# Token ranks from per-partition counts kept by GpSimd, and sorted rows without pads written at run time, in a graph attention layer with routed experts

## The diff under test

Four things change together.

- Ranks. Before, a rank was a triangular product over the one-hot rows, products with ones for the tiles ahead, and a product that adds the running totals, a 32-bit row that VectorE copied out of PSUM after every block. Now GpSimd keeps, for each of the 128 partitions and 28 pairs, a bf16 count of the tokens so far (`count`), and TensorE sums these over the partitions in products with ones; the first row of each pair's region is a bf16 product of one row.
- Pads. No pads are written once the totals are known. Each pair's region in DRAM has one tile of pads ahead of it, written once in block 1. The last tile of a pair reaches back so that it ends at the pair's last row; its first rows are then pads or rows that the tile before has done already, and these get an out-of-bounds token number by a mask that GpSimd adds (`mask_id`, for the tiles from 33 on). The table has three groups in place of four.
- Layernorm. The addition of epsilon to the variance goes from VectorE to GpSimd (`root`), 48 times.
- Block 15. The four scalings of its context go from GpSimd (`scale`) to VectorE (`scale_last`), and some additions are reordered.

```diff
+GROUPS = [(12, 0, sure(12)), (14, sure(12), sure(14)), (15, sure(14), FFN_TILES)]
 REST = len(GROUPS) - 1
 GROUP_OF = {at: g for g, (_, at, _) in enumerate(GROUPS)}
...
 
 
...
@@ -361,6 +372,10 @@
                     load_x(u + 3)
                 if is_block(u - 1):
                     load_post(u - 1)
+                if u == 1:
+                    sp.dma_start(sorted_tiles.rearrange("(n r) p d -> r p n d", r=ROOM)[FRONT - 1],
+                                 pad_row[:].rearrange("p (a d) -> p a d", a=1).to_broadcast([P, NP, ROW]))\
+                        .then_inc(spare_padded, 16)
 
             sp.wait_ge(clipped, STEPS - CHUNKS)
...
-
-            sp.wait_ge(spare_padded, 16)
+            sp.wait_ge(spare_padded, 16 * 2)
...
-                at = sp.value_load(table[0:1, i, 0:1], min_val=0, max_val=SPARE)
+                at = sp.value_load(table[0:1, i, 0:1], min_val=0, max_val=(STOCK - 1) * P)
                 r = i % XT_RING
                 need(sp, out_stored[r], 16 * (i // XT_RING))
-                sp.dma_start(near[:, xt_at[r]:xt_at[r] + ROW],
-                             sorted_tiles[bass.ds(at, 1)].rearrange("a p d -> (a p) d")).then_inc(xt_loaded[r], 16)
-                if i == PAD_LOAD:
-                    sp.wait_ge(pad_at_ready, 1)
-                for k in SP_PADS[max(2 * (i - PAD_LOAD), 0):max(2 * (i - PAD_LOAD) + 2, 0)]:
-                    pad(k)
+                sp.dma_start(near[:, xt_at[r]:xt_at[r] + ROW], sorted_rows[bass.ds(at, P), :])\
+                    .then_inc(xt_loaded[r], 16)
             for r in range(XT_RING):
                 sp.wait_ge(out_stored[r], 16 * len(range(r, FFN_TILES, XT_RING)))
...
-                to = rank_ps(v)[:, 0:(TILES + 1) * NP].rearrange("p (t n) -> p t n", n=NP)
-                pe.matmul(to[:, 0:TILES, :], tri[:], one_hot[:], start=True, stop=False, skip_group_check=True)
-                pe.matmul(to[:, TILES, :], all_ones[:], one_hot[:, TILES - 1, :], start=False, stop=False,
+                to = rank_ps(v)[:, 0:TILES * NP].rearrange("p (t n) -> p t n", n=NP)
+                pe.matmul(to[:], tri[:], one_hot[:], start=True, stop=False, skip_group_check=True)
+                pe.matmul(to[:], all_ones[0:1, :], first_row[:].to_broadcast([1, TILES, NP]), start=False, stop=False,
                           skip_group_check=True)
-                for t in range(TILES - 1):
-                    pe.matmul(to[:, t + 1:TILES + 1, :], all_ones[:],
-                              one_hot[:, t:t + 1, :].to_broadcast([P, TILES - t, NP]),
-                              start=False, stop=False, skip_group_check=True)
-                if v == 0:
-                    pe.wait_ge(ranks_begun, 1)
-                before = first_rank[0:1] if v == 0 else totals[:, (v - 1) % 2]
-                pe.matmul(to[:], one_row[:], before.to_broadcast([1, TILES + 1, NP]), start=False, stop=True,
+                pe.wait_ge(counted, TILES * (v + 1))
+                pe.matmul(to[:, 0, :], all_ones[:], counts[:, (v + 1) % 2, TILES, :], start=False, stop=False,
+                          skip_group_check=True)
+                pe.matmul(to[:, 1:TILES, :], all_ones[:], counts[:, v % 2, 1:TILES, :], start=False, stop=True,
                           skip_group_check=True).then_inc(rank_filled, 1)
 
             def project(v, tiles=range(TILES)):
...
@@ -523,11 +522,12 @@
 
 
             def columns(g):
-                pe.wait_ge(n_row_ready, g + 1)
+                v = GROUPS[g][0]
+                pe.wait_ge(counted, TILES * (v + 1))
+                pe.wait_ge(ranks_ready, v + 1)
                 need(pe, table_ready, g)
-                if g == 0:
-                    pe.wait_ge(one_hot_ready, 13)
-                ins = pe.matmul(table_ps[g][0:NP, 0:1], n_row[:, g, :], one_row[:, 0:1], start=True, stop=True)
+                ins = pe.matmul(table_ps[g][0:NP, 0:1], counts[:, v % 2, TILES, :], all_ones[:, 0:1],
+                                start=True, stop=True)
                 if g == 0:
                     for k in range(3):
...
@@ -542,9 +542,12 @@
             def lookup(g):
                 n = GROUPS[g][2] - GROUPS[g][1]
                 pe.wait_ge(owner_ready, g + 1)
+                pe.wait_ge(row_of_ready, g + 1)
                 to = table_ps[g][0:1, 16:16 + 4 * n].rearrange("a (k i) -> a k i", k=4)
-                pe.matmul(to[:, 0, :], base_col[:, g:g + 1], owner[:, g, 0:n], start=True, stop=False)
-                pe.matmul(to[:, 0, :], one_row[:, 0:1], count_f[0:1, 0:n], start=False, stop=True)
+                if g == REST:
+                    pe.wait_ge(twice_own_ready, 1)
+                    pe.matmul(twice_ps, all_ones[0:NP, :], twice_own[:, 0:n], start=True, stop=True)
+                pe.matmul(to[:, 0, :], one_column[0:NP, 0, 0:1], row_of[:, g, 0:n], start=True, stop=True)
                 for k in range(3):
                     ins = pe.matmul(to[:, 1 + k, :], offsets[:, k:k + 1], owner[:, g, 0:n], start=True, stop=True)
                 ins.then_inc(table_filled, 1)
...
@@ -858,10 +852,6 @@
                 for t in range(TILES):
                     ins = dve.bn_aggr(l["mv"][:, t, 0:2], l["stats"][:, t, :])
                 ins.then_inc(l["s_mv"], 1)
-                dve.wait_ge(l["s_mv"], v + 1)
-                if v == 0:
-                    dve.wait_ge(ident_ready, 1)
-                dve.tensor_reduce(l["var"][:, :, 0], l["mv"][:, :, 1:3], AXIS.X, ALU.add).then_inc(l["s_var"], 1)
 
             def prepare_bound(half, c):
                 dve.wait_ge(adj_loaded[2 * half + c // 4], 16)
@@ -899,10 +889,18 @@
                 dve.reciprocal(z_inv[:, v % 2].rearrange("p k s a -> p s (k a)"), z_part[:, :, 0:CHUNKS])\
                     .then_inc(z_inverted, 1)
 
+            def scale_last(j):
+                at = (CHUNKS * (BLOCKS - 1) + j) % PARTS
+                pair = ctx_part[:, at:at + 2]
+                dve.wait_ge(z_inverted, BLOCKS)
+                dve.wait_ge(ctx_turned, STEPS)
+                dve.tensor_tensor(pair, pair, z_inv[:, (BLOCKS - 1) % 2, j:j + 2].to_broadcast([P, 2, SQUARES, DH]),
+                                  ALU.mult).then_inc(last_scaled, 1)
+
             def add_last(j):
                 v = BLOCKS - 1
                 to, at = ctx_sum[:, v % 2], (CHUNKS * v + j) % PARTS
-                dve.wait_ge(ctx_scaled, CHUNKS // 2 * v + j // 2 + 1)
+                dve.wait_ge(last_scaled, j // 2 + 1)
                 if j == 1:
                     need(dve, ctxT_ready, v - 1)
                     first = ctx_part[:, at - 1]
@@ -935,15 +933,15 @@
                 dve.tensor_reduce(code[:, :, 0], best_at[:, :, 0:2], AXIS.X, ALU.add).then_inc(code_ready, 1)
                 dve.wait_ge(code_ready, v + 1)
                 need(dve, rank_filled, v)
+                need(dve, counted, TILES * v)
                 dve.tensor_tensor(one_hot[:], code.to_broadcast([P, TILES, NP]),
                                   code_table[:].to_broadcast([P, TILES, NP]), ALU.is_equal).then_inc(one_hot_ready, 1)
 
             def place(v):
                 dve.wait_ge(rank_filled, v + 1)
-                ranks = rank_ps(v)[:, 0:(TILES + 1) * NP].rearrange("p (t n) -> p t n", n=NP)
-                dve.tensor_tensor(own_rank[:], ranks[:, 0:TILES, :], one_hot[:], ALU.mult).then_inc(own_rank_ready, 1)
...
@@ -973,6 +963,7 @@
                 dve.tensor_copy(n_col[:, one], table_ps[g][0:NP, 0:1]).then_inc(n_col_ready, 1)
                 dve.wait_ge(n_col_ready, g + 1)
                 kind, less = (1, ALU.is_lt) if g == REST else (0, ALU.is_le)
+                dve.tensor_scalar(back_col[:, one], n_col[:, one], float(P), None, ALU.subtract)
                 dve.tensor_scalar(over[:, g, :], edge[:, kind, :], n_col[:, one], None, less).then_inc(over_ready, 1)
                 dve.wait_ge(over_ready, g + 1)
                 dve.tensor_reduce(tiles_col[:, one], over[:, g, :], AXIS.X, ALU.add).then_inc(tiles_ready, 1)
@@ -994,8 +985,25 @@
                 dve.wait_ge(inside_ready, g + 1)
                 dve.scalar_tensor_tensor(out=owner[:, g, 0:n], in0=count_f[:, 0:n], scalar=begin_col[:, one],
                                          in1=inside[:, g, 0:n], op0=ALU.is_ge, op1=ALU.mult)
-                dve.scalar_tensor_tensor(out=base_col[:, one], in0=done_col[:, one], scalar=begin_col[:, one],
-                                         in1=home[:], op0=ALU.subtract, op1=ALU.add).then_inc(owner_ready, 1)
+                dve.tensor_scalar(from_col[:, one], done_col[:, one], begin_col[:, one], float(P), ALU.subtract, ALU.mult)\
+                    .then_inc(owner_ready, 1)
+                dve.wait_ge(owner_ready, g + 1)
+                if g == REST:
+                    dve.tensor_scalar(ahead_col[:], from_col[:, one], back_col[:, one], None, ALU.subtract)\
+                        .then_inc(ahead_ready, 1)
+                dve.tensor_scalar(row_in[:, g, 0:n], edge[:, 1, 0:n], from_col[:, one], back_col[:, one],
```

(149 more changed lines are left out.)

42 lines of the change are left out of this document (14 added, 28 removed).

## What the kernel has to compute

```python
def _L0_gnn_ref(x, adj_matrix, Wq, bq, Wk, bk, Wv, bv, Wo, bo, gamma, beta):
    ...
    scores = jnp.einsum('bhnd,bhjcd->bhnjc', q, kc) / jnp.sqrt(jnp.asarray(Dh, dtype=q.dtype))
    scores = jnp.clip(scores, -10.0, 10.0)
    mask = adj_matrix.reshape(N, Nc, CHUNK)[None, None]
    scores = jnp.where(mask == 0, jnp.asarray(-10.0, scores.dtype), scores)
    attn = jax.nn.softmax(scores, axis=-1)
    ctx = jnp.einsum('bhnjc,bhjcd->bhnd', attn, vc)
    ...
def _L0_ffn_ref(x, Wg, bg, W1, b1, W2, b2):
    ...
    gate_scores = x @ Wg + bg
    _, idx = jax.lax.top_k(gate_scores, K)
    mask = jax.nn.one_hot(idx, E, dtype=x.dtype).sum(axis=-2)
    ...
    h = jax.nn.gelu(jnp.einsum('td,edh->teh', xf, W1) + b1[None], approximate=False)
    y = jnp.einsum('teh,ehd->ted', h, W2) + b2[None]
    out = jnp.einsum('ted,te->td', y, mf)
    ...
x = x + _L0_gnn_ref(_layernorm(x, axis=-1), adj, ...)
x = x + _L0_ffn_ref(_layernorm(x, axis=-1), ...)
```

## Where the time went without the edit

| what | value |
|---|---|
| median of 3 runs | 786.76 us |
| profiled execution, its time / its span | 787.06 us / 785.4 us |
| busy, share of the span | PE 696.0 us (89%), DVE 632.0 (80%), ACT 490.5 (62%), POOL 579.3 (74%) |
| chain that ended last, shares | DVE 33%, PE 31%, issue 20%, ACT 7%, POOL 4%, DMA 2% |
| 200 to 400 us (attention): busy | PE 190.22 us, DVE 189.25, ACT 138.98, POOL 170.41 |
| DVE clip L883 | 128 of 2282 ns; idle before them 26.7 us in all |
| four ones products of a rank (L498, L501) | 178, 188, 202 and 209 ns, 16 of each |
| small products of POOL, 128x4 (L1238, L1243) | 212 and 202 ns, 48 of each |
| idle of POOL before L1276, ended by DVE z_inv | 57.2 us in all |

### One profiled run, no edit

One profiled execution on the slowest core, in us unless ns is written; L12 is line 12 of the kernel. 1 busy time (PEld: TensorE's weight loads), 2 busy tenths in 40 slices (PEclk: granted clock), 3 DMA queues, 4 the chain that ended last, 5 costly groups with the idle time before them and its releaser, 6 DMA issues.

```text
span 785.4 us, 17174 instructions
## 1 busy us (share of the span) xinstructions
PE 696.0 (89%) x5435; PEld 361.9 (46%) x5435; DVE 632.0 (80%) x1478; ACT 490.5 (62%) x874; POOL 579.3 (74%) x665
## 2 busy tenths in 40 slices
PE   4798899999999999999999999886878869999994
PEld 2222223333333332333333333231567759999994
DVE  4799989999999999999999989999886545545552
ACT  4565676766767667676676776554546436666672
POOL 6778495887978879798797987978687456445453
PEclk9999999999999999999999999999989989999998
DMA  7200000111010010100100001041213256323330
GB/s 266 84 1 28 14 15 14 35 35 41 16 42 32 28 51 15 42 27 29 55 15 28 21 23 42 14 136 42 82 56 93 76 174 185 99 76 90 104 88 1
DMA packets 45256, 45.43 MB, mean 58 GB/s; under 512 B 7414, under 2 KB 39425, under 8 KB 44721
## 3 DMA queue, kind: packets, MB, share of 16 engines
q1 hardware_dynamic: 38672, 29.47, 13.5%
q0 software_dynamic: 6304, 14.07, 5.1%
q10 hardware_dynamic: 192, 0.80, 0.3%
HBM read 31.46 MB, written 18.34 MB: 63 GB/s over the span
## 4 chain that ended last, share of the span: by engine, by line
DVE 33%; PE 31%; issue 20%; ACT 7%; POOL 4%; DMA 2%; SPq 1%; DVEq 1%; POOLq 0%; another core or an unknown queue 0%; ACTq 0%
DVE e L883 14%; PE scores_ps L569 9%; PE scores_ps L415 6%; DVE ctx_part L891 6%; PE z_ps L595 5%; PE ctx_ps L595 4%; DVE ln_stats L855 4%; ACT e L704 3%; ACT x_rows L709 3%; DMA near<-in_x 2%; DVE ln_mv L859 2%; DVE best_at L931 1%; PE ctx_ps L427 1%; POOL ctx_part L1276 1%; PE z_ps L434 1%
## 5 line engine op out<-in xcount | busy, mean ns | idle before, releaser
L704 ACT ACTIVATE e<-e 128x2048 f32<-128x2048 f32 x128 | 244.7, 1911 | 181.5 <-DVE e L883 181.3
L883 DVE SCALAR_TENSOR_TENSOR e<-scores_ps,bound_mem 128x2048 f32<-128x2048 f32 x128 | 292.2, 2282 | 26.7 <-PE scores_ps L415 26.6
L1276 POOL TENSOR_TENSOR ctx_part<-ctx_part,z_inv 128x1024 f32<-128x1024 f32 x64 | 124.3, 1942 | 57.2 <-DVE z_inv L899 57.2
L1298 POOL DMA_INDIRECT out<-e,near x91 | 89.9, 988 | 83.4 <-issue 54.7
L769 ACT ACTIVATE e<-scores_ps,bound_mem 128x128 f32<-128x128 f32 x364 | 104.0, 370 | 73.3 <-PE scores_ps L569 65.7
L434 PE MATMUL z_ps<-e,one_column 128*32 128x512 f32 x1024 | 133.3, 592 | 0.0
L1288 POOL TENSOR_TENSOR ctx_sum<-ctx_sum,ctx_part 128x512 f32<-128x512 f32 x90 | 115.5, 1284 | 7.0 <-POOL ctx_sum L1288 0.4
L569 PE MATMUL scores_ps<-e,bound_mem 128*128 128x128 f32 x728 | 100.3, 282 | 11.1 <-DVE bound_mem L1034 9.1
L569 PEld LDWEIGHTS scores_ps<-e,bound_mem 128*128 128x128 f32 x728 | 90.8, 196 | 14.2 <-issue 9.7
L891 DVE STREAM_TRANSPOSE ctx_part<-ctx_ps 128x512 f32<-128x512 f32 x128 | 90.2, 705 | 0.1
L1250 POOL DMA_INDIRECT sorted_rows<-x_rows,slot x64 | 63.6, 994 | 22.1 <-issue 21.8
(11 more groups left out here) (158 smaller groups left out, 991.2 us busy)
## 6 DMA issues: line engine op xcount, KB each, us to landing
near<-sorted_rows SPq DMA_DIRECT2D x91, 130.0 KB
near<-in_x SPq DMA_DIRECT2D x16, 256.0 KB, 2.8
bound_mem<-in_adjT SPq DMA_DIRECT2D x4, 1024.0 KB, 10.1
x_post<-in_x SPq DMA_DIRECT2D x16, 256.0 KB, 2.7
sorted_rows<-sorted_rows SPq DMA_DIRECT2D x12, 130.0 KB
out<-e,near POOLq DMA_INDIRECT x91
sorted_rows<-sorted_rows POOLq DMA_DIRECT2D x10, 130.0 KB
sorted_rows<-x_rows,slot POOLq DMA_INDIRECT x64
```

The source lines that it names most:

```text
L704: nc.scalar.activation(every, every, ACT.Exp, scale=SCORE_SCALE).then_inc(exp_done, 1)
L883: dve.scalar_tensor_tensor(out=e[:, s % E_RING], in0=scores_ps[:], scalar=-CLIP, in1=to, op0=ALU.max, op1=ALU.min).then_inc(clipped, 1)
L1276: nc.gpsimd.tensor_tensor(pair, pair, z_inv[:, v % 2, j:j + 2].to_broadcast([P, 2, SQUARES, DH]), ALU.mult).then_inc(ctx_scaled, 1)
L1298: nc.gpsimd.indirect_dma_start(out=out_rows, out_offset=bass.IndirectOffsetOnAxis(ap=near_u[:, id_at:id_at + 1], axis=0), in_=e_flat[:, at ...
```

## A guess before measuring

VectorE was taken to bound the attention loop and TensorE the expert stage, at 1.9 us a tile. Gains of 5 to 9 us in the loop and 1 to 5 us behind it, about 10 us, gave 786.8 to 777 us, range 768 to 785.

## On the chip

Slower: a run takes 0.57% more time than it did.

| | before | after |
|---|---|---|
| median of 12 runs each | 787.70 us (786.31 to 790.07) | 792.14 us (790.34 to 795.51) |
| profiled execution, its time / its span | 787.06 / 785.4 us | 792.01 / 790.3 us |
| mean granted clock of TensorE | 0.981 | 0.972 |
| busy PE / DVE / ACT / POOL | 696.0 / 632.0 / 490.5 / 579.3 us | 694.9 / 623.2 / 489.9 / 612.4 us |

The kernel is slower: the ratio is 1.0057, with a 95% interval from 1.0039 to 1.0076. The forecast was 777 us, from 768 to 785.

A forecast was written before the change was run, and what follows sets the result against it.

The forecast's parts named there:

- a gain of 5 to 9 us in the loop: Attention loop: variance sums off VectorE 4 to 7 us, totals copy 1 to 2 us, shorter rank 1 us.
- of 1 to 5 us behind it: Expert stage: 3 to 6 us gained, against scalings at nothing to 2 us and a longer last table at about 1 us.
- A variance sum on VectorE's path is worth 0.08 to 0.16 us: End of each statistics call: removing one of 48 sums saves that on the path, together 4 to 7 us.
- GpSimd has 3.6 us of waiting a block, so 1.5 us more costs nothing: Attention loop: seven small GpSimd operations, counts and variance adds, fit into its wait for the inverted sums; nothing lost.
- The copy of the totals is worth 1 to 2 us: Attention loop: VectorE's copy of the totals, 156 ns x16, goes, saving about 1 to 2 us.
- the shorter rank 1 us: Rank product: TensorE saves some 0.8 us a block, but the chain does not pass through it, so 1 us counted.
- The four scalings moved to VectorE are nothing to plus 2 us: Start of expert stage: four 1.94 us scalings load VectorE but relieve GpSimd; counted against the gain, nothing to 2 us.
- A table group fewer and no pads at run time bring 3 to 6 us in the expert stage: Expert stage: one table group with two waits goes, three rank products shorten, 28 pad transfers vanish; 3 to 6 us gained.
- The strongest way to the other side: Start of expert stage: loaded VectorE and TensorE awaiting counts of blocks 14 and 15 outweigh loop's gain, 793 us; slower 0.09.

## Afterwards

### Why the prediction was wrong

**The main cause.** The change took 48 variance sums of 161 ns from VectorE, busy 189.25 of 200 us in the attention loop, and gave them to GpSimd, where each takes 236 ns. Two of the three per block fall between the inversion of the softmax sums and the end of the context sum. That stretch of GpSimd had no slack: it ended at 315.06 us in one block, and VectorE read its result from 315.10 us on. After the change it is 0.46 us longer (22.98 us against 22.52), VectorE comes about 0.5 us earlier, and it waits 1.00 us; over the kernel this wait is 13.3 us, where it was 1.1. Behind it the next clip, VectorE's first operation on a block's scores, waits 0.2 us less for them, so 0.25 us a block is lost in the end. A block takes 33.36 us in place of 33.11; thirteen blocks in the middle of the loop take 432.57 us in place of 429.12, and the span grew by 4.9 us in all. Moving these additions alone in the kernel before made it slower by 2.3 us by the ratio (1.0029, 1.0007 to 1.0051) and brought the whole wait, 13.4 us, and the whole loss in the loop, 536.35 us from first to last clip against 532.98 before and 536.37 after the change; moving them back in the kernel after took the wait to 0.7 us and the period to 33.12 us, with all counts left on GpSimd, and the kernel to 0.9993 of the one before.

**The second cause.** In the expert stage the ranks of blocks 14 and 15 need counts that GpSimd makes late in its own order: behind a residual and a store for block 14, and for block 15 behind a store that itself waited 3.19 us for VectorE. TensorE stood 3.45 and 2.35 us for them, and the tiles around came 3.9 and 3.0 us later. With these late counts, four each of blocks 14 and 15, made by VectorE the wait fell to 1.1 us in all and the kernel to 0.9987 of the one before; with the variance additions on VectorE in both kernels, moving the late counts there too brought 3.4 us. In the 15 us that hold the first wait TensorE's granted clock was 0.77 where it was 1.00 before, so part of its matmuls ran at 1.2 GHz, half of 2.4 GHz: eight of them took 2.05 us in place of 1.06. The Trainium skill, "TensorE: Matmul & The Clock Gate", Part 1, says that the array falls to 1.2 GHz after idling and is at 2.4 GHz when busy. The traces agree: in the kernel before, TensorE was busy 0.52 of the 5 us from 574.35 us on, and the granted clock of the next 5 us was 0.50. What share of the loss is the clock's was not separated from the wait: with the late counts on VectorE and the stop down to 1.09 us the clock of the 5 us behind it was still 0.66; with the variance additions on VectorE too and a stop of 0.97 us it was 1.00.

**The steps, one by one.** The forecast was a gain of 5 to 9 us in the loop (its terms, 4 to 7, 1 to 2 and 1 us, add up to 6 to 10) and of 1 to 5 us behind it. In the profiled executions the loop got 3.39 us longer and the expert stage 1.23 us longer. The two steps that failed are the wait that a saving of VectorE has to pass, and the idle time of GpSimd that was taken to be free wherever work is put.

- *A variance sum on VectorE's path is worth 0.08 to 0.16 us.* Right in kind, too small in size: the steps that hold one became 0.19 to 0.23 us shorter. But the step that failed comes right behind it: that the saving reaches the end of the block. It was not checked against the wait for GpSimd. VectorE waits for GpSimd once a block, and all that is saved between the inversion and that wait is lost in it.
- *GpSimd has 3.6 us of waiting a block, so 1.5 us more costs nothing.* This is the step that turned the sign. The idle time was there, but all of it ahead of the first scaling, and only work between the end of the context sum and that scaling is free. It was also less: 3.6 us is a mean over 16 waits that the first three lift, with 6.59, 10.95 and 7.97 us; a typical block had 2.37 us. The four counts, 1.18 us, were put there and cost nothing in the loop: with the variance additions back on VectorE and the counts on GpSimd the period was 33.12 us against 33.11. Two of the three variance additions of a block were put behind the first scaling, where the free time was 0.04 us.
- *The copy of the totals is worth 1 to 2 us, the shorter rank 1 us.* Neither shows: the step that holds both became 0.02 us shorter, and the clip that ends it waits 0.25 us for TensorE's scores in both kernels, so time that VectorE saves there turns into waiting. With both causes taken out, the loop was 533.36 us against 532.98 before, so they bring nothing at all there.
- *The four scalings moved to VectorE are nothing to plus 2 us.* By the sum this was meant as a cost; none shows. Counted from the last clip of the loop, expert tile 5 comes to its final addition at 35.3 us before, at 35.05 us with the variance additions moved alone, and at 32.4 to 33.4 us in the kernel after and the three variants of it, which have the scalings on VectorE; so the early lead comes from the rest of the change, in which the scalings are the part that lies there; no run has them alone. The scaling takes 1216 ns on VectorE and 1942 on GpSimd. The Trainium skill, "GPSIMD Engine Reference", section 3.1, gives 1.96 times the time of VectorE for an addition of two float32 tensors on GpSimd at 2048 elements a partition. For this product at 1024 elements the trace shows 1.60 times; no run has the page's addition.
- *A table group fewer and no pads at run time bring 3 to 6 us in the expert stage.* The place of the gain is right and its sum too large. With the two causes taken out, the stage is 3.4 us shorter than before (221.42 against 224.83 us) in an execution 2.0 us under its kernel's median, for the pads, the table group, the shorter ranks and the scalings together. How it divides was not measured.
- *The strongest way to the other side* was TensorE waiting for the counts of blocks 14 and 15, at 793 us. It named the second cause, and its time is close to the measured 792.14 us by luck: its other half was VectorE with the four scalings and a longer last table, and it left the gain in the loop standing, where most of the loss came to lie.

So the change holds a gain of 3.1 us, which the kernel shows (785.47 us, ratio 0.9961) once the variance additions and the last two counts are made by VectorE. Two placements on GpSimd cost more than that.

### What to carry to other kernels

Idle time of an engine is a place, not only an amount: before work is moved to an engine that is 74% busy, look in the timeline at who reads its next result and how long that result lies ready. Here the counts went ahead of the wait and were free, and 0.46 us a block behind it cost 0.25 us a block and all that the move had saved. And a small new input to an engine that must not stop, as the counts are to TensorE's rank, should be made by an engine that reaches it early in its own order; the count that follows its one-hot rows on VectorE costs 0.3 us an operation there and cuts a stop of 3.45 us to about 1 us.

### What the runs showed of the hardware

Four additions of 128x28 in bf16, each on the result of the one before, take 1.18 us on GpSimd from start to end, and one is busy 241 ns in the mean. A 128x4 product in float32 is busy 202 to 212 ns, so seven times the elements cost 29 to 39 ns more (in another type). In the 15 us that hold TensorE's stop of 3.45 us its granted clock was 0.77 of 2.4 GHz, and its 79 matmuls there took 11.14 us, where 123 had taken 14.23 us before the change. A stop of 1.09 us at the same place was followed by a clock of 0.66 over 5 us in one kernel, and one of 0.97 us by a clock of 1.00 in another.
